# Convolution stage by halves of the tokens, the first half's normalisation inside the last expert jobs

## What was changed

The normalisation of the first half goes into the last expert jobs of all engines. The split of the weights waits for the last matmul of the jobs and no longer for the last combine, and its low parts move from GpSimd to VectorE. The projection and the convolution take the two halves of the tokens one after the other, with gates in pairs of tiles; the turns of the second half have two PSUM banks of their own. VectorE's last combines stand between the taps of the first half, and the second half's normalisation stands among its parts on three engines. The gathered rows get other places in memory, and the copies of weights to HBM (`keep`) are issued over 42 jobs in place of 48.

```diff
+HALF = [[("F", 0, h), ("F", 1, h), ("G", 4 * h), ("F", 2, h), ("G", 4 * h + 1), ("F", 3, h), ("G", 4 * h + 2),
+         ("F", 4, h), ("G", 4 * h + 3), ("F", 5, h)] for h in range(NG)]
+PROJECTED = HALF[0] + HALF[1]
+BACK = [(m, h) for h in range(NG) for m in range(FM)]
+def evictions(*job):
+    n = 0
+    for j in PROJECTED:
+        n += 2
+        if j == job:
+            return n
+def convolved(m, h):
+    return FM * h + m + 1
+def back(m, h, r):
+    return 2 * BACK.index((m, h)) + r + 1
+def normal_bank(ph, m):
+    return 2 + 4 * (m // 4) + m % 2 if ph == 1 else m % 4
...
@@ -718,10 +764,16 @@
                     turn_hidden(q - 1)
                 if q >= 2:
                     down(q - 2)
+                if f == 0 and q == NJ - 3:
+                    pe.wait_ge(s["xl_ok"], len(TURNED[0]))
+                    turn_pair(1, 0)
+                    turn_pair(1, 1)
+                if f == 0 and q in (NJ - 1, NJ):
+                    turn_pair(1, q - NJ + 3)
...
         def project():
-            pe.wait_ge(s["xlo_ok"], 2 * NP)
-            pe.wait_ge(s["attn_lo"], 2)
+            pe.wait_ge(s["xlo_ok"], NP + NP // 2)
...
+            def turn(m, h):
+                pe.wait_ge(s["conv_ok"], convolved(m, h))
+                for r in range(2):
                     if m > 0:
-                        pe.wait_ge(s["tq_ev"], 4 * (m - 1) + r + 1)
+                        pe.wait_ge(s["tq_ev"], back(m - 1, h, r))
                     for i in range(4):
...
-            features(0)
-            features(1)
+            features(0, 0)
+            features(1, 0)
+            pe.wait_ge(s["attn_lo"], 3)
             gate_tiles(0)
-            for m in range(FM - 2):
-                turn(m)
-                features(m + 2)
-                if m < 3:
-                    gate_tiles(m + 1)
+            features(2, 0)
+            gate_tiles(1)
+            turn(0, 0)
+            features(3, 0)
+            gate_tiles(2)
+            turn(1, 0)
+            features(4, 0)
+            gate_tiles(3)
+            turn(2, 0)
+            layernorm(1, 1)
+            features(5, 0)
+            turn(3, 0)
+            pe.wait_ge(s["xlo_ok"], 2 * NP)
+            features(0, 1)
+            turn(4, 0)
+            features(1, 1)
+            turn(5, 0)
+            gate_tiles(4)
+            features(2, 1)
+            gate_tiles(5)
+            turn(0, 1)
+            features(3, 1)
+            gate_tiles(6)
+            turn(1, 1)
+            features(4, 1)
+            gate_tiles(7)
+            turn(2, 1)
+            features(5, 1)
+            turn(3, 1)
             decays()
-            turn(FM - 2)
+            turn(FM - 2, 1)
             grams(turn)
...
-                if f == 0 and 0 <= q - FIRST[0][0] - 2 < KEPT:
-                    keep(q - FIRST[0][0] - 2)
+                if f == 0 and q == NJ - 5:
+                    deviation_of(1, 0)
+                if f == 0 and q == NJ - 4:
+                    first_normals(1, 0)
+                if f == 0 and q == NJ - 2:
+                    high_part(1, 0)
+                    high_part(1, 1)
+                if f == 0 and q in (NJ - 1, NJ):
+                    high_part(1, q - NJ + 3)
+                for i in range(KEPT):
+                    if f == 0 and q == FIRST[0][0] + 1 + i * 42 // KEPT:
+                        keep(i)
...
-            act.wait_ge(s["moe_ok"], 1)
-            act.copy(wqkvh[:, :, :], wqkv_r[:, :, :]).then_inc(s["attn_hi"], 1)
+            act.wait_ge(s["dn_ok"], NJ)
+            act.wait_ge(s["kept_ok"], 16 * KEPT)
+            act.copy(wqkvh[:, :, 0:2 * P], wqkv_r[:, :, 0:2 * P]).then_inc(s["attn_hi"], 1)
+            act.copy(wqkvh[:, :, 2 * P:FEAT], wqkv_r[:, :, 2 * P:FEAT]).then_inc(s["attn_hi"], 1)
             act.copy(wgabh[:, :, :], wgab_r[:, :, :]).then_inc(s["attn_hi"], 1)
-
-        def convolve():
             act.wait_ge(s["wo_sc"], 1)
             act.copy(woh[:, :, :], wo_r[:, :, :]).then_inc(s["wo_sc"], 1)
...
-            features(0)
-            features(1)
+            features(0, 0)
+            features(1, 0)
             gate_tiles(0)
-            for m in range(3):
-                silu_turned(m)
-                features(m + 2)
-                gate_tiles(m + 1)
-                squares(m)
+            features(2, 0)
+            gate_tiles(1)
+            silu_turned(0, 0)
+            features(3, 0)
+            squares(0, 0)
+            gate_tiles(2)
+            silu_turned(1, 0)
+            features(4, 0)
+            squares(1, 0)
+            gate_tiles(3)
+            silu_turned(2, 0)
+            deviation_of(1, 1)
+            layernorm(1, 1)
+            features(5, 0)
+            squares(2, 0)
+            silu_turned(3, 0)
+            features(0, 1)
+            silu_turned(4, 0)
+            features(1, 1)
+            silu_turned(5, 0)
+            gate_tiles(4)
+            features(2, 1)
+            gate_tiles(5)
+            silu_turned(0, 1)
+            features(3, 1)
+            squares(0, 1)
+            gate_tiles(6)
+            silu_turned(1, 1)
+            features(4, 1)
+            squares(1, 1)
+            gate_tiles(7)
+            silu_turned(2, 1)
+            squares(2, 1)
             decay_and_beta()
-            silu_turned(3)
-            features(5)
+            silu_turned(3, 1)
+            features(5, 1)
...
+                if f == 0 and q == NJ - 5:
+                    layernorm_stats(1, 0)
+                if f == 0 and q == NJ - 4:
+                    normals(1, 0)
+                if f == 0 and q == NJ - 2:
+                    low_part(1, 0)
+                    low_part(1, 1)
+                if f == 0 and q in (NJ - 1, NJ):
+                    low_part(1, q - NJ + 3)
...
+            blocks_of = [slice(h * NT * NQ // 2, (h + 1) * NT * NQ // 2) for h in range(NG)]
+            def tap(m, h, i):
+                link(v.scalar_tensor_tensor(out=ysums[m][:, blocks_of[h], :], in0=cb[:, m % 2, blocks_of[h], i:i + CH],
+                                            scalar=cw[:, m, i:i + 1], in1=ysums[m][:, blocks_of[h], :],
                                             op0=ALU.mult, op1=ALU.add))
-            def taps(m):
-                v.wait_ge(s["tap_ok"], m + 1)
-                v.wait_ge(s["halo_ok"], m + 1)
+            def taps(m, h):
+                v.wait_ge(s["tap_ok"], convolved(m, h))
+                if h == 1:
+                    v.wait_ge(s["halo_ok"], m + 1)
                 for i in range(1, PAD):
-                    tap(m, i)
...
-            for m in range(4):
-                taps(m)
-                last_tap(m)
-                if 0 < m < 3:
-                    square_sums(m - 1)
+            taps(0, 0)
+            last_tap(0, 0)
+            combine(NC + 3)
+            combine(NC + 4)
+            taps(1, 0)
+            last_tap(1, 0)
+            combine(NC + 5)
+            combine(NC + 6)
+            taps(2, 0)
+            last_tap(2, 0)
+            combine(NC + 7)
+            layernorm_stats(1, 1)
+            square_sums(0, 0)
+            taps(3, 0)
+            normals(1, 1)
+            last_tap(3, 0)
+            low_part(1, 4)
+            low_part(1, 5)
+            square_sums(1, 0)
+            low_part(1, 6)
+            low_part(1, 7)
+            taps(4, 0)
+            last_tap(4, 0)
+            taps(5, 0)
+            square_sums(2, 0)
+            last_tap(5, 0)
+            taps(0, 1)
+            last_tap(0, 1)
+            taps(1, 1)
+            last_tap(1, 1)
+            taps(2, 1)
+            last_tap(2, 1)
+            square_sums(0, 1)
+            taps(3, 1)
+            last_tap(3, 1)
+            square_sums(1, 1)
             softplus_in()
-            square_sums(2)
+            square_sums(2, 1)
             softplus_mid()
-            taps(4)
+            taps(4, 1)
             decay()
-            last_tap(4)
+            last_tap(4, 1)
...
                 if r == 3:
-                    tap(5, 1)
+                    tap(5, 1, 1)
                 if r == 5:
-                    tap(5, 2)
+                    tap(5, 1, 2)
                 if r == 7:
-                    last_tap(5)
+                    last_tap(5, 1)
...
-        feed_forward(0)
-        for g in range(NG):
-            layernorm_stats(1, g)
-            layernorm(1, g)
+        combine = feed_forward(0)
+        v.wait_ge(s["dn_ok"], NJ)
+        v.wait_ge(s["kept_ok"], 16 * KEPT)
+        v.memset(cb[:, :, 0:B, 0:PAD], 0.0).then_inc(s["cbz"], 1)
+        v.wait_ge(s["attn_hi"], 1)
+        v.tensor_tensor(wqkvl[:, :, 0:2 * P], wqkv_r[:, :, 0:2 * P], wqkvh[:, :, 0:2 * P].bitcast(F32),
+                        ALU.subtract).then_inc(s["attn_lo"], 1)
         v.wait_ge(s["small_in"], 16 * 11)
         v.wait_ge(s["rattn"], 16 * 13)
         v.tensor_scalar(wo_r[:, :, :], wo_r[:, :, :], nwt[:, 0:1], None, ALU.mult).then_inc(s["wo_sc"], 1)
-        convolve()
+        v.wait_ge(s["attn_hi"], 2)
```

(170 more changed lines are left out.)

40 lines of the change are left out of this document (19 added, 21 removed).

## The program it belongs to

```python
x = x + 0.5 * ffn(layernorm(x))       # 8 experts, the best 2 of each token, and a shared one
x = x + attention(layernorm(x))
x = x + 0.5 * ffn(layernorm(x))

def short_conv(x, w):                 # 4 taps along a sequence
    xp = jnp.pad(x, ((0, 0), (K - 1, 0), (0, 0)))
    return silu(sum(xp[:, i:i + T, :] * w[:, i] for i in range(K)))
# attention(h):
q, k, v = short_conv(h @ Wq), short_conv(h @ Wk), short_conv(h @ Wv)
beta = sigmoid(h @ Wb)
g = -exp(A_log) * softplus(h @ Wa + dt_bias)
o = gated_delta_rule(q, k, v, g, beta)          # q and k are divided by their norms
o = o * rsqrt(mean(o * o) + EPS) * norm_weight * silu(h @ Wg)
return o @ Wo
```

## Where the time went without the edit

| | |
|---|---|
| time, median of 3 runs | 709.67 us (704.62 to 710.57) |
| the profiled execution: its time, its span | 708.2 us, 706.4 us |
| busy TensorE, VectorE, ScalarE, GpSimd | 71%, 68%, 44%, 39% of the span |
| last matmul of the first feed-forward, next work of TensorE | starts at 191.59 us, 221.31 us |
| gathers of the second half on GpSimd | 16, from 191.25 to 211.05 us |
| granted clock of TensorE, 205 to 234, 250 to 280 us | 0.50, 1.00 |
| two evictions of feature chunks, L1128 | start at 269.24 and 270.64 us |
| a turn of 16 transposes, L760 | 1.75 us |
| from one turn to the next (four chunks, four gate tiles, one turn) | 263.25 to 274.91 us |
| a table load of ScalarE | 1.28 us |

### One profiled run, no edit

How to read it: one execution, slowest core, us unless ns; L and a number is a source line. 1 busy time by engine, 2 the same in 40 slices (tenths; PEclk the granted TensorE clock), 3 DMA queues, 4 the chain that set the end, 5 groups by cost and what they waited for, 6 DMA issues and landing times.

```text
span 706.4 us, 16736 instructions
## 1 busy us (share of the span) xinstructions
PE 499.8 (71%) x5998; PEld 454.0 (64%) x5998; DVE 480.3 (68%) x1006; ACT 312.8 (44%) x820; POOL 278.7 (39%) x289
## 2 busy tenths in 40 slices
PE   2668999898802999664400059889855799999993
PEld 1267899888802798534300058778844689999992
DVE  4887444466556368899979829878884654446665
ACT  4652355554305588940292012333333335555540
POOL 1548600251173110099679856440007170025134
PEclk9979899999955799868855569999976789999997
DMA  9993566696530000000520043542512244346435
GB/s 231 307 355 119 175 212 209 191 280 207 180 105 5 1 1 1 0 0 4 91 89 0 0 125 73 158 131 66 138 60 96 61 137 147 122 131 206 127 99 165
DMA packets 87491, 84.91 MB, mean 120 GB/s; under 512 B 35332, under 2 KB 79796, under 8 KB 87156
## 3 DMA queue, kind: packets, MB, share of 16 engines
q1 hardware_dynamic: 64480, 53.78, 26.1%
q0 software_dynamic: 6144, 16.79, 7.7%
q10 hardware_dynamic: 16788, 13.27, 6.5%
HBM read 42.35 MB, written 41.45 MB: 119 GB/s over the span
## 4 chain that ended last, share of the span: by engine, by line
PE 51%; DVE 15%; DMA 11%; POOL 10%; issue 6%; SPq 4%; ACT 2%; POOLq 0%; ACTq 0%; DVEq 0%
PE ps L381 11%; PE ps L382 11%; PE ps L383 11%; DMA xin<-sorted_x 4%; PE ps L638 3%; POOL U L1457 3%; PE ps L675 3%; POOL tmpP L1451 3%; DMA sorted_x<-zero 3%; POOL yg L1344 2%; PE ps L869 2%; DVE ysum L1731 2%; PE ps L848 2%; PE ps L882 2%; POOL sorted_x L1331 2%
## 5 line engine op out<-in xcount | busy, mean ns | idle before, releaser
L1344 POOL DMA_INDIRECT yg<-sorted_y,posi x64 | 61.1, 955 | 178.9 <-DMA sorted_y<-ysb 146.0
L1650 DVE TENSOR_TENSOR a<-sil,ps 128x176 f32<-128x176 f32 x124 | 41.5, 335 | 108.1 <-ACT sil L1046 107.9
L1331 POOL DMA_INDIRECT sorted_x<-xn,posi x64 | 66.2, 1035 | 96.1 <-issue 81.8
L1046 ACT ACTIVATE sil<-ps 128x176 f32<-128x176 f32 x124 | 39.3, 317 | 105.3 <-PE ps L383 105.2
L381 PE MATMUL ps<-w2h,al 88*128 (+1 forms) x248 | 82.5, 333 | 1.1 <-DVE al L1663 1.1
L381 PE MATMUL ps<-w13h,xl 128*128 (+1 forms) x216 | 72.5, 336 | 4.4 <-issue 3.8
L382 PE MATMUL ps<-w2l,ah 88*128 (+1 forms) x248 | 71.7, 289 | 0.0
L383 PE MATMUL ps<-w2h,ah 88*128 (+1 forms) x248 | 71.5, 288 | 0.0
L382 PE MATMUL ps<-w13l,xh 128*128 (+1 forms) x216 | 71.4, 331 | 0.0
L383 PE MATMUL ps<-w13h,xh 128*128 (+1 forms) x216 | 71.3, 330 | 0.0
L869 PE MATMUL ps<-R,ttp 64*64 64x64 f32 x384 | 15.6, 243 | 68.2 <-DMA ttp<-inv_in 66.0
(11 more groups left out here) (237 smaller groups left out, 1452.0 us busy)
## 6 DMA issues: line engine op xcount, KB each, us to landing
xin<-sorted_x SPq DMA_DIRECT2D x92, 128.0 KB, 2.4
sorted_y<-ysb SPq DMA_DIRECT2D x92, 128.0 KB
sorted_x<-zero SPq DMA_DIRECT2D x8, 736.0 KB, 12.7
kept_w13h<-w13h ACTq DMA_DIRECT2D x18, 176.0 KB
kept_w13l<-w13l ACTq DMA_DIRECT2D x18, 176.0 KB
w13h<-kept_w13h SPq DMA_DIRECT2D x18, 176.0 KB, 3.9
w13l<-kept_w13l SPq DMA_DIRECT2D x18, 176.0 KB, 4.6
r<-in_L_ffn_w_dram SPq DMA_DIRECT2D x16, 176.0 KB, 5.4
```

What stands on the lines that cost most here:

```text
L1046: act.activation(t["sil"][:, q % 2, :], ps[:, q % 2, 0:HID], ACT.Silu).then_inc(s["silu_ok"], 1)
L1331: pool.indirect_dma_start(sorted_x[g][:, :], bass.IndirectOffsetOnAxis(ap=ffn[f]["posi"][:, g, n * TOP + k:n * TOP + k + 1], axis=0), rows ...
L1344: pool.indirect_dma_start(t["yg"][:, slot % GR, :], None, sorted_y[g][:, :], bass.IndirectOffsetOnAxis(ap=ffn[f]["posi"][:, g, n * TOP + k ...
L1650: v.tensor_tensor(t["a"][:, q % 2, :], t["sil"][:, q % 2, :], ps[:, q % 2, HID:UP], ALU.mult).then_inc(s["a_ok"], 1)
```

## Expected

Bound by a serial chain leaving the matmul engine empty between last expert job and convolution; 26 us up to the fifth convolution plus 5 to 6 in taps, about 32 of 709.67, gave 678 us, range 666 to 692.

## Measured

Change in run time: -3.2%.

The changed kernel took 683.44 us (median of four runs), against 709.09 us for the kernel before on the same chip. That is 25.7 us less; the prediction was 678 us, 666 to 692. The ratio of the fast runs, which leaves out one slow run of the changed kernel at 694.63 us, is 0.968, 95% interval 0.962 to 0.974. The profiled execution took 682.64 us, with a span of 680.7 us against 706.4.

The account below looks back on a forecast made before the run.

Parts of the forecast that it names:

- An empty TensorE during the gathers is filled: Between last expert job and convolution: TensorE idles from about 192 to 221 at half clock; the first half would project then.
- The last job ends 2 to 4 us later through two table loads of ScalarE: At the last expert job: ScalarE takes on a Sqrt and a Silu table load, 1.28 us each, ending it 2 to 4 us later.
- What remains serial is the gather, then the second half's normalisation: Ahead of the second half's projection: only the gathers, then a normalisation that took about 7 us before, stay serial.
- 232: Time in us near which the second half's projection should start, after ScalarE's square, gate pair, silu, table load and the normalisation.
- the 215.5 assumed: Time in us near which the second half's gathers were to end, with the last expert job 2 to 4 us later.
- TensorE bounds the second half: From the second half's projection, near 232, TensorE sets the pace until about 266; before, it was busy without gap 266 to 280.
- 31 us and two half turns: TensorE's second half: 12 feature chunks of 1.40 us, eight gate tiles of about 1.1, six half turns of 0.9; plus two first-half turns.
- The fifth convolution ends 26 us earlier: End of the fifth convolution: near 275 against 301.5 before, after softplus, last square sums and taps; 26 us less.
- The shorter taps among the grams give 5 to 6 us: VectorE's part-five taps among the grams (2.94, 6.01, one like 2.35) fall to half a length: 5 to 6 us less.

## Review

### Why the prediction held, and which of its steps missed

The time fell from 709.09 to 683.44 us (ratio 0.962 to 0.974); 678 had been forecast, 666 to 692. The main cause of the gain is that TensorE projects the first half of the tokens while GpSimd still gathers the rows of the second: the projection started at 193.48 us in place of 233.77. With the second half combined and normalised first, and all else of the change kept, the grams (the products of keys behind the convolution) ended 11.5 us later, counted from the silu of the last job of sorted rows; that is over half of the 21.0 us that the change saves up to there. With the first half's normalisation put behind the jobs they ended 5.1 us later. The remaining 4.4 us were not separated.

- **An empty TensorE during the gathers is filled: right.** It stood from about 192 to 221 us at half clock; now it is busy for all of 200 to 213 us at a granted clock of 1.00.
- **The last job ends 2 to 4 us later through two table loads of ScalarE: right in size.** From the silu of the last job of sorted rows to the last matmul of the jobs it took 191.59 - 181.24 = 10.4 us before and 191.58 - 177.59 = 14.0 after, 3.6 us more. The two loads account for 2.2 of it: the next silu came 4.14 us behind in place of 1.90. That does not show in the times of the two profiles because that silu came 3.65 us earlier after the jobs ahead, and runs with the same code reach it between 176.5 and 183.1 us.
- **"What remains serial is the gather, then the second half's normalisation": wrong.** The gathers were issued by 209.46, but the last combine (VectorE adding gathered rows to x) ended at 218.8. It stood on VectorE behind the taps of three parts, and each part took 6.57 us there (two taps and a last one 3.82, two combines 2.75). The second half's projection then started at 235.67, not 232, although the gathers ended earlier than the 215.5 assumed. Counted from the silu of the last job of sorted rows the miss is larger: 232 was 50.8 us behind it, and the start came 58.1 us behind it. What the forecast put between the two, ScalarE's work ahead of the normalisation and the normalisation itself, was sized well: 16.9 us from the end of the last combine to that start, for the 16.5 from 215.5 to 232. Nor is VectorE the only limit: with two of the three taps of VectorE left out in four parts of the first half (10 us) the fifth convolution came only 1.9 us earlier, because TensorE's own round takes 5.83 us per part. In the first half VectorE and TensorE are almost equally full.
- **TensorE bounds the second half: right.** It was busy 23.00 of 23.00 us from 243 to 266, and the turns (TensorE transposing a part back) are 5.8 us apart, half of the 11.66 before. The forecast's own terms, 31 us and two half turns behind 232, add up to 264.8, where it wrote about 266.
- **The fifth convolution ends 26 us earlier: near.** It ended 24.0 us earlier in the times of the two profiles, of which 3.65 lie in the jobs ahead of the change and 20.4 are the change's.
- **The shorter taps among the grams give 5 to 6 us: mis-sized, 1.2 us measured.** The three taps took 2.94, 6.01 and 2.34 us before and 1.87, 4.94 and 1.28 after, 3.2 us less and not half. The middle one waits for a GpSimd multiplication: moved behind it, it took 1.28 us. It ended 2.14 us behind that multiplication before and 1.08 after, so only this end was halved. The forecast had read it as a long operation that scales with its size. Another 1.8 us went into waits of VectorE for TensorE's gram products, which by then held the chain.

Summed, 32 us were forecast and the medians differ by 25.7. Counted from the silu of the last job of sorted rows to the end of the span, the change is worth 22.1 us, in two pairs of profiles alike, and when both kernels were run again the medians, 704.12 and 681.56 us, differed by 22.6. So the sum was about 10 us too high: 5.6 of it up to the fifth convolution, 4 to 5 in the taps among the grams. That the time came within 6 us of the forecast is in part luck, as the jobs ahead of the change came to that silu 3.65 us earlier.

On the slow tap the Trainium skill (page "SBUF — State Buffer", section "SBUF: two separate sides") says that an operation of VectorE with two SBUF inputs and a GpSimd operation that reads SBUF hold a shared pair of ports one at a time, for a whole instruction. The traces agree: GpSimd's multiplication ended at 314.65 and the tap at 315.73, 1.08 us behind it, and such a half tap takes 1.28 us with no operation of GpSimd beside it. The same pattern stands ahead of the grams and costs more there: three multiplications of VectorE took 5.54, 4.27 and 3.17 us and each ended 1.61 or 1.62 us behind an operation of GpSimd, while one of twice their size took 3.36 us with nothing on GpSimd beside it at 323.19 but a fill of memory. No run moved these. The timelines of VectorE and GpSimd in the changed kernel, for the second of them:

```profile
292.36 4.27 DVE L1964 TENSOR_TENSOR qkv<-qkv,ss_qk 128x1536 f32<-128x1536 f32 x1
```

```profile
291.57 3.44 POOL L1503 TENSOR_TENSOR ltn<-dec,ident 128x1536 f32<-128x1536 f32 x1
```

### What to carry to other kernels

When a serial stretch is filled with work of the next stage, the new end is set by the engine that interleaves both: add up its work per part, and that of the engine it trades parts with, before the old wait is taken as the limit. Before an operation's time is scaled with its size, see whether a neighbour's operation ends just before it does; then it is a wait, and halving the operation halves only what is left. Small differences between variants are better measured from a common mark in the trace than from the whole time, when the same code ahead of it already varies by several microseconds.

### What the runs showed of the hardware that was not expected

TensorE waits among the gram products (small products of 32x32 by 32x64) for nothing that the profile shows, at the same point of its stream in two programs: in the changed kernel behind 110 + 18 products since the wait before, and, with a convolution tap of VectorE moved to a later place, behind 128. It lasted 1.88 and 4.21 us, and ended at 318.98 and 319.29 us, so moving the tap did not let TensorE go on earlier. In the repeat and the three other variants it stood behind 110 + 18 products too and lasted 1.67 to 1.82 us. Each product has a weight load of its own, which makes 256 instructions between the two waits. The Trainium skill (page "Runtime: NRT & Kernel Launch", section "Instruction fetch mechanics") says that an engine's instructions come in blocks of 256 through a DMA queue of its own, mostly hidden. The count agrees with that size of block. That the wait is such a fetch, here not hidden, is an inference from the count; no run took it away.

The expert jobs vary more than the later stages: the silu of the last job of sorted rows came between 176.5 and 183.1 us in eight profiles, while the end of the fifth convolution, counted from it, agreed within 0.3 us in the three profiles (the changed kernel, its repeat, and the run with the moved tap) whose code up to there was the changed kernel's (+99.8, +100.1, +100.1).
